# Sums over tokens for the attention scores: from a 33rd column of the score products to products of their own

## The diff under test

The context copy c33 is dropped, and the score products read the context itself, 32 columns wide. The sum of q over the tokens becomes one product of one column for each sequence, xn by a column of ones, into banks 4 and 5. ScalarE makes qsum from it, ahead of bc for the second half (first half's qsum) and ahead of vT (second half's). GpSimd makes t2. VectorE adds t2 after waiting for it. As two of the residual products write banks 4 and 5, they wait for qsum.

```diff
-        c33 = sb("c33", [P, B, H, HD + 1])
...
-        G = [ps[:, g, 0:GB * (HD + 1)].rearrange("p (b j) -> p b j", j=HD + 1) for g in range(GN)]
+        G = [ps[:, g, 0:GB * HD].rearrange("p (b j) -> p b j", j=HD) for g in range(GN)]
+        XSUM = [ps[:, 4 + g, 0:GB] for g in range(GN)]
...
-            pool.memset(c33[:, :, :, HD], 1.0).then_inc(ones_col, 1)
...
             for g in range(GN):
+                pool.wait_ge(qsum_done, 2 * (g + 1))
+                pool.tensor_tensor(t2[:, g], qsum[:, :, g * GB:(g + 1) * GB].unsqueeze(3).to_broadcast([D, 2, GB, HD]),
+                                   row[:, 1].unsqueeze(2).to_broadcast([D, 2, GB, HD]), ALU.mult).then_inc(bias_done, 1)
...
+            def token_sums(g):
+                sc.wait_ge(factors, 2)
+                sc.wait_ge(xsum_ps, g + 1)
+                for m in range(2):
+                    sc.activation(qsum[:, m, g * GB:(g + 1) * GB], XSUM[g], ACT.Identity, bias=bq_sum[:, m:m + 1],
+                                  scale=col[:, m:m + 1]).then_inc(qsum_done, 1)
+
+            token_sums(0)
             context_sums(1)
+            token_sums(1)
             sc.wait_ge(cT_in, 16)
...
-                gs = slice(g * GB, (g + 1) * GB)
-                v.wait_ge(c_in[g], 16)
-                v.tensor_copy(c33[:, gs, :, 0:HD], cn[:, gs, :].rearrange("p b (h j) -> p b h j", h=H)).then_inc(c33_done, 1)
                 normed(g)
...
                 v.wait_ge(g_ps, GB * (g + 1))
-                for m in range(2):
-                    k = mark(v.tensor_scalar(part(qsum[:, m], g), G[g][:, :, HD], col[:, m:m + 1], bq_sum[:, m:m + 1],
-                                             ALU.mult, ALU.add))
                 v.wait_ge(bc_done, 2 * (g + 1))
...
-                after(k)
-                v.tensor_tensor(t2[:, g], qsum[:, :, g * GB:(g + 1) * GB].unsqueeze(3).to_broadcast([D, 2, GB, HD]),
-                                by_head(row[:, 1]), ALU.mult)
                 after(last[g])
                 last[g] = mark(v.tensor_tensor(s[:, g], s[:, g], by_head(row[:, 0]), ALU.mult))
 
-            both(lambda g: v.tensor_tensor(s[:, g], s[:, g], t2[:, g], ALU.add))
+            for g in range(GN):
+                after(last[g])
+                v.wait_ge(bias_done, g + 1)
+                last[g] = mark(v.tensor_tensor(s[:, g], s[:, g], t2[:, g], ALU.add))
...
                 warm(6 - 4 * g, 6)
-                pe.wait_ge(c33_done, g + 1)
                 for b in range(GB):
...
-                        mm = pe.matmul(G[g][hs, b, :], xn[:, n, hs], c33[:, n, h, :], start=True, stop=True)
+                        mm = pe.matmul(G[g][hs, b, :], xn[:, n, hs], cn[:, n, hs], start=True, stop=True)
                     mm.then_inc(g_ps, 1)
+                for b in range(GB):
+                    mm = pe.matmul(XSUM[g][:, b:b + 1], xn[:, g * GB + b, :], ones[:, 0:1], start=True, stop=True)
+                mm.then_inc(xsum_ps, 1)
...
             for i in range(4):
                 if i >= 2:
                     pe.wait_ge(bc_done, 2 * (i - 1))
+                else:
+                    pe.wait_ge(qsum_done, 2 * (i + 1))
                 pe.matmul(ATT[i], ones[:], bp[:].unsqueeze(1).to_broadcast([P, 2, D]), start=True, stop=False)
```

More of the change, by code:

```diff
@@ L218, in program @@
         xn_dve = sem("xn_dve"); xn_act = sem("xn_act")
-        g_ps = sem("g_ps"); c33_done = sem("c33_done")
+        g_ps = sem("g_ps"); xsum_ps = sem("xsum_ps"); qsum_done = sem("qsum_done"); bias_done = sem("bias_done")
         s_done = sem("s_done"); exp_done = sem("exp_done"); attn_done = sem("attn_done")
@@ L570, in _ @@
                 v.wait_ge(g_ps, GB * (g + 1))
-                for m in range(2):
-                    k = mark(v.tensor_scalar(part(qsum[:, m], g), G[g][:, :, HD], col[:, m:m + 1], bq_sum[:, m:m + 1],
-                                             ALU.mult, ALU.add))
                 v.wait_ge(bc_done, 2 * (g + 1))
                 for m in range(2):
-                    last[g] = mark(v.scalar_tensor_tensor(out=s[:, g, m], in0=G[g][:, :, 0:HD], scalar=col[:, m:m + 1],
+                    last[g] = mark(v.scalar_tensor_tensor(out=s[:, g, m], in0=G[g], scalar=col[:, m:m + 1],
                                                           in1=part(bc[:, m], g), op0=ALU.mult, op1=ALU.add))
-                after(k)
-                v.tensor_tensor(t2[:, g], qsum[:, :, g * GB:(g + 1) * GB].unsqueeze(3).to_broadcast([D, 2, GB, HD]),
-                                by_head(row[:, 1]), ALU.mult)
                 after(last[g])
                 last[g] = mark(v.tensor_tensor(s[:, g], s[:, g], by_head(row[:, 0]), ALU.mult))
-            both(lambda g: v.tensor_tensor(s[:, g], s[:, g], t2[:, g], ALU.add))
+            for g in range(GN):
+                after(last[g])
+                v.wait_ge(bias_done, g + 1)
+                last[g] = mark(v.tensor_tensor(s[:, g], s[:, g], t2[:, g], ALU.add))
             both(lambda g: v.tensor_reduce(smax[:, g], flat(s, g), AX, ALU.max))
@@ L821, in _ @@
             warm(14, 6)
-            pe.wait_ge(ones_col, 2)
+            pe.wait_ge(ones_col, 1)
             pe.wait_ge(small_in, 16)
```

## What the kernel has to compute

```python
# x, ctx: (8, 128 tokens, 128 channels), 4 heads of 32 channels, scale = 128 ** -0.5
def _channel_attention(qm, km, vm, scale):
    ...
    scores = jnp.einsum('bhdn,bhen->bhde', qh, kh) * scale      # channels x channels, summed over tokens n
    attn = jax.nn.softmax(scores, axis=-1)
    out = jnp.einsum('bhde,bhen->bhdn', attn, vh)
    ...
att_global = _channel_attention(q * wqg + bqg, k * wkg + bkg, v * wvg + bvg, scale)
att_local = _channel_attention(q * wql + bql, k * wkl + bkl, v * wvl + bvl, scale)
x = x + 2.0 * (att_global + att_local) * wp + bp                # q = layernorm(x), k = v = ctx
x = x + _L0_ffn_ref(_layernorm(x, axis=-1), ...)                # 8 experts, the best 2 for each token
```

## The kernel as it stood

| | us |
|---|---|
| median of three runs | 115.56 |
| lowest, highest | 115.16, 115.78 |
| the profiled execution | 115.08 |
| its span | 113.3 |
| first score work of VectorE (L572) | 9.09 |
| last scores less their maximum, first half (L588) | 13.97 |
| start of the attention products (L869) | 17.71 |
| first gather of tokens (L345) | 32.92 |

### Profiler output for the unedited kernel

The page is one execution under the profiler, slowest core; times in us unless marked ns, Lnnn a source line. Parts: engine busy times, 40 slices in busy tenths (PEclk is TensorE's granted clock), DMA queues, the critical chain, the costliest instruction groups (busy, mean ns, idle before and its releaser), DMA issues.

```text
span 113.3 us, 2677 instructions
## 1 busy us (share of the span) xinstructions
PE 103.5 (91%) x880; PEld 89.2 (79%) x880; DVE 91.8 (81%) x300; ACT 59.0 (52%) x163; POOL 63.4 (56%) x76
## 2 busy tenths in 40 slices
PE   6999988996795899999999999999999999979970
PEld 2346727962251899999999999999999999969860
DVE  5799995578967697989999999898999999877280
ACT  0559436589300575655555555666666666530811
POOL 7770000343037778877777777777877777630000
PEclk9999999999999999999999999999999999999999
DMA  2999999950502112121112112111113221110944
GB/s 69 280 347 424 426 415 416 420 210 0 197 6 46 35 42 52 41 54 57 49 49 52 43 42 60 52 38 37 48 48 52 49 48 49 46 54 20 261 137 139
DMA packets 7024, 13.91 MB, mean 123 GB/s; under 512 B 1153, under 2 KB 4354, under 8 KB 7010
## 3 DMA queue, kind: packets, MB, share of 16 engines
q1 hardware_dynamic: 4016, 9.50, 22.3%
q0 software_dynamic: 1472, 3.11, 11.5%
q10 hardware_dynamic: 1522, 1.12, 3.3%
HBM read 11.15 MB, written 2.59 MB: 121 GB/s over the span
## 4 chain that ended last, share of the span: by engine, by line
PE 59%; DMA 13%; DVE 12%; POOL 6%; issue 5%; ACT 1%; SPq 0%; ACTq 0%; POOLq 0%; DVEq 0%
PE ps L933 16%; PE ps L937 16%; PE ps L947 15%; DMA cc<-results_dram 5%; PE ps L869 3%; DMA results_dram<-y,dst_i 3%; DMA xg<-tokens_dram,src_i 3%; DMA xs<-x 3%; POOL xg L345 2%; PE ps L923 2%; POOL rstd L325 2%; PE ps L818 2%; POOL results_dram L350 2%; PE ps L883 2%; PE ps L915 1%
## 5 line engine op out<-in xcount | busy, mean ns | idle before, releaser
L450 ACT ACTIVATE act<-ps,ws 128x128 f32<-128x128 f32 x92 | 33.6, 367 | 24.0 <-PE ps L933 20.4
L772 DVE SCALAR_TENSOR_TENSOR hT<-ps,ws,act 128x128 f32<-128x128 f32 x92 | 31.4, 349 | 6.4 <-ACT act L450 1.2
L937 PE MATMUL ps<-xT,ws 128*128 128x128 f32 x184 | 35.8, 276 | 0.3 <-DVE hT L772 0.3
L933 PE MATMUL ps<-xT,ws 128*128 128x128 f32 x184 | 35.7, 275 | 0.4 <-ACT xT L441 0.4
L345 POOL DMA_INDIRECT xg<-tokens_dram,src_i x23 | 26.5, 1151 | 13.0 <-issue 6.7
L350 POOL DMA_INDIRECT results_dram<-y,dst_i x21 | 24.6, 1172 | 7.4 <-issue 4.3
L933 PEld LDWEIGHTS ps<-xT,ws 128*128 128x128 f32 x184 | 27.9, 192 | 0.6 <-issue 0.6
L937 PEld LDWEIGHTS ps<-xT,ws 128*128 128x128 f32 x184 | 27.9, 192 | 0.6 <-DVE hT L772 0.5
L720 DVE COPY ws<-w_all 128x1672 f32 x23 | 23.7, 1029 | 1.6 <-DVE expert_i L716 0.9
L947 PE MATMUL ps<-ws,hT 128*128 128x128 f32 x184 | 24.4, 276 | 0.4 <-DVE y L741 0.4
L947 PEld LDWEIGHTS ps<-ws,hT 128*128 128x128 f32 x184 | 22.4, 192 | 0.6 <-DVE y L741 0.6
(11 more groups left out here) (146 smaller groups left out, 100.5 us busy)
## 6 DMA issues: line engine op xcount, KB each, us to landing
w_all<-wpack SPq DMA_DIRECT2D x8, 836.0 KB, 13.2
tokens_dram<-xn SPq DMA_DIRECT2D x2, 272.0 KB, 2.2
cc<-ctxn SPq DMA_DIRECT2D x2, 256.0 KB, 4.9
cc<-ctxT SPq DMA_DIRECT2D x1, 512.0 KB, 6.2
cc<-results_dram SPq DMA_DIRECT2D x2, 256.0 KB, 4.7
cc<-results_dram ACTq DMA_DIRECT2D x2, 256.0 KB, 5.0
xg<-tokens_dram,src_i POOLq DMA_INDIRECT x23, 3.1
results_dram<-y,dst_i POOLq DMA_INDIRECT x21, 2.6
```

The lines of the kernel that those rows point to most:

```text
L450: sc.activation(act[:, t % 2, c, :], gate_of(FC * t + c), ACT.Gelu, bias=ws[:, t % SLOTS, 2 * F + c:2 * F + c + 1]).then_inc(act_done, 1)
L772: v.scalar_tensor_tensor(out=hT[:, t % 2, c, :], in0=up_of(FC * t + c), scalar=ws[:, t % SLOTS, 2 * F + FC + c:2 * F + FC + c + 1], in1=ac ...
L933: pe.matmul(gate_of(k), ws[:, w, c * P:(c + 1) * P], xT[:, q, :], start=True, stop=True).then_inc(gate_ps, 1)
L937: pe.matmul(up_of(k), ws[:, w, F + c * P:F + (c + 1) * P], xT[:, q, :], start=True, stop=True).then_inc(up_ps, 1)
```

## On the chip

The edit cost 2.8% of the run time.

| | before | after |
|---|---|---|
| median | 115.36 us (4 runs) | 118.17 us (4 runs, 118.05 to 118.37) |
| ratio | | 1.0282, 95% interval 1.0229 to 1.0336 |
| the profiled execution, its span | 115.08, 113.3 us | 118.15, 116.4 us |
| first context sums on TensorE | 6.31 us | 7.58 us |
| start of the attention products | 17.71 us | 20.06 us |

The change made the kernel 2.8 us slower by the medians, 3.2 us by the ratio.

The account below looks back on a forecast made before the run. TensorE's queue and VectorE's score chain were taken to meet at the attention: 1.4 us of products minus 0.8 us slack, or the parallel second way, the larger about 0.5 us; 115.56 + 0.45 gives 116.0 us, 8 in 10 between 115.3 and 116.7.

Parts of the forecast that it names:

- the products on TensorE: Ahead of the attention, four one-column products a half add 0.7 us each half to TensorE's queue, 1.4 us in all.
- everything behind the attention stays as it was: From the attention up to the gather everything is a chain, so its length was said to stay unchanged.
- the delay of the attention: Attention products, from 17.71 us before: said to start about 0.6 us later, 0.5 if narrower products and the dropped copy save.
- The slack of 0.8 us: TensorE's waits at the attention: 0.5 us behind the attention weights and 0.3 us behind blk, to be subtracted from added products.
- The second way: Second half's qsum on ScalarE, GpSimd's bias, then vT: exp comes 0.2 to 0.4 us later, in parallel with TensorE's delay.
- VectorE's gain of 1.5 us: Two qsum steps and t2 in each half leave VectorE's score chain, about 1.5 us in all, turning into a wait.
- The way to the other side: One-column products cost almost nothing, bias there by 11.9 us, VectorE keeps 0.7 us of its gain: 114.9 us.

## Review

### Why the prediction was wrong

It gave 116.0 us, 8 times in 10 between 115.3 and 116.7, and 118.17 us was measured. The direction was right, and so was the mechanism that the products on TensorE delay the attention; but a whole cost was missing, and the sizes ahead of the attention were too small.

**The step that failed** is the sentence that everything behind the attention stays as it was, so that the delay of the attention is the change of the time, and with it the belief that an instruction taken from VectorE can only give time back. The main cause of the measured 2.8 us, as far as a run isolates one, is that VectorE's program became five instructions shorter, waits counted: with five empty instructions put back at VectorE's start and nothing else changed, the kernel took 116.5 us instead of 118.2. So 1.7 us of the 2.8 go away, and the 1.0 us that stays is nearer to the 0.45 us that were forecast. (The two were not measured side by side; the kernel before took 115.4 us beside the 118.2 and 115.5 us beside the 116.5, where the changed kernel with its eight products made 128 columns wide took 118.0 us.)

VectorE stands still now and then at places that are fixed in its program. In the kernel before, these fell ahead of the copy of the expert weights, where nobody waits. In the changed kernel they fall ahead of hT, the experts' hidden values that TensorE reads next, in two tiles of the expert loop (0.44 and 0.42 us idle, 0.3 us lost each) and ahead of the copies into blk (0.26 us, and the attention starts 0.3 us later by it). With the five instructions put back all three stops were gone from these places, and the loop took 60.3 us from first to last result tile, against 60.2 before and 60.8 in the changed kernel. With the moves to ScalarE and GpSimd alone, without the products, the loop had the same stops; with the products alone, on VectorE's old program, it had none. That ties them to VectorE's program and not to TensorE's.

These stops are 0.9 us of the 1.7. The other 0.8 us lie, in the two profiled executions, in an earlier start of the context sums (7.01 instead of 7.58 us) and in a shorter end behind the loop (0.3 us). No run shows that VectorE's five instructions caused these, so this half stays open. Nor does the shorter program show as a cost in every kernel: with the moves alone, stops and all, the time was that of the kernel before within the noise (ratio 1.0015, 0.9967 to 1.0063). From the first context sums to the attention that kernel was 0.25 us quicker than before; with the products in TensorE's queue as well it took 1.08 us longer.

What makes VectorE stop was not tested. Counted in the built program, from 0 and with waits and register loads, the stops of the changed kernel stand directly ahead of VectorE's instructions 64, 192 and 320, so 128 apart. In the kernel before, 192 and 320 fall on copies of the expert weights (at 45.15 us with 0.17 us idle, at 73.06 us with 0.15 us), and 64 on the scaling of the scores (15.42 us), where no idle time shows. The Trainium skill, page "Runtime: NRT & Kernel Launch", section on instruction fetch mechanics, says that an engine's instruction memory is refilled in blocks of 256 instructions while it runs, and that the cost of crossing a block is mostly hidden. Stops at a fixed spacing in the program fit such refills in kind, but the spacing here is 128 and not 256; no run here shows that they are refills, and a stop of 0.44 us in the critical chain is not hidden.

**The delay of the attention** was forecast at 0.5 to 0.6 us, and 2.35 us was measured: 1.27 us because the context sums began later (7.58 instead of 6.31 us), about 0.8 us from the products, and 0.3 us from the late copies into blk.

**The products on TensorE** were said to hold its queue for 0.7 us a half, 1.4 us in all, against 0.8 us of slack, and so to cost 0.5 to 0.6 us. They held it for 0.98 and 1.00 us: the size was taken from products of eight columns between others and was too small by 0.6 us in all. Made 128 columns wide they held it for 1.09 and 1.10 us, so one column buys nearly nothing. The Trainium skill, page "TensorE: Matmul & The Clock Gate", section on loading the stationary operand, puts the time of a weight load at the number of its columns divided by 1.2, in ns; for 128 columns that is 107 ns. The trace has eight loads in 0.97 us, 121 ns each, which agrees in kind. With the products alone added to the kernel before, the time rose by 0.6 us by the ratio (1.0054), the forecast's own number, but in part by luck: with the measured 1.98 us of products and 0.8 us of slack the sum would have been 1.2 us.

**The slack of 0.8 us** was real, and there was more of it: with the products alone, fillers and attention follow without a gap, and the first 32 score products take 0.51 us instead of 0.74, as they no longer wait for the normalised tokens xn. In the kernel before:

```profile
8.07 0.74 PE L843 MATMUL ps<-c,xn 128*32 128x33 f32 x32
```

**The second way**, over ScalarE and GpSimd, was said to cost 0.2 to 0.4 us and to be hidden under the first. GpSimd's bias took 0.62 us, against 0.6 estimated, and the last addition waited 0.92 us for it: VectorE's gain of 1.5 us did turn into a wait. But qsum took 0.60 us a half and not 0.4, and as the products ended at 13.1 us and not 11.4, vT came to its end at 16.05 us. Both paths came late, so that relief on TensorE's alone gave nothing: with eight fillers fewer ahead of the attention the time stayed at 118.0 us. The moves by themselves cost nothing that can be measured.

**What the rows did not warn of** is that the start of the context sums moves from run to run. Before, 0.8 us of slack lay behind it; in the changed kernel TensorE's queue has 0.3 us left. An execution with the context sums at 6.58 us (the products 128 columns wide) took 117.0 us, one of the changed kernel with them at 7.58 took 118.2. The tile c33 does not decide it: with it in place the sums began at 6.66 us in one kernel and at 7.19 in another. Sometimes the landing of the context leads into them, sometimes the fourteen filler products of TensorE's start (5.42 and 5.92 us long in two traces). Whether the start is late more often in the changed kernel stays open.

**The way to the other side**, 114.9 us, asked for products that cost almost nothing beside their weight loads. The weight loads are their cost.

### What to carry to other kernels

A product of one column costs here what its weight load costs (0.25 us each, 0.27 with 128 columns). A sum that rides along as a 33rd column of products that are made anyway is nearly free on TensorE (32 products held the queue for 0.44 us with 33 columns and with 32), and its own products in an always full TensorE queue are not. Before taking a few instructions from an engine, look in its timeline for short stops that no releaser explains, and where they fall; if a kernel becomes slower in a stage that was not touched, put the same number of empty instructions back at that engine's start and compare the stage. When two paths arrive at a meeting point within some tenths of each other, a gain on one alone is next to no gain.

### What was not expected of the hardware

- VectorE stops for 0.16 to 0.44 us at places that go with its program, 128 instructions apart. The two in the loop are ten tiles apart, and of the same length to 0.01 us in each of the five traces with the changed VectorE program. Five empty instructions move them from ahead of hT to ahead of the copy, and the loop becomes 0.5 us shorter.
- The granted clock fell to 0.50 for about 3.4 us behind the two sets of one-column products in two of the profiled executions (mean 0.985), while TensorE was busy throughout by the records; in the 27 runs of the kernel before that were made beside the experiments it was never under 0.995. An execution of the changed kernel with it (118.19 us) was no slower than one without (118.15 us). With the products alone, three of the nine executions had a mean of 0.981 to 0.985 and took 117.4 to 117.7 us, against 115.5 to 116.4 for the others; why is open.
- The first context sums started anywhere from 6.3 to 7.6 us, in kernels whose transfers are issued at the same times to within 0.01 us.
